# Attention products issued in threes, weighted sums in ones and twos, in a five-stage transformer kernel

**Profile.** The page is one execution under the profiler, slowest core; times in us unless marked ns, Lnnn a source line. Parts: engine busy times, 40 slices in busy tenths (PEclk is TensorE's granted clock), DMA queues, the critical chain, the costliest instruction groups (busy, mean ns, idle before and its releaser), DMA issues. The chain is left out here.

```text
span 1892.0 us, 35947 instructions
## 1 busy us (share of the span) xinstructions
PE 1452.1 (77%) x9600; PEld 1129.3 (60%) x9601; DVE 1325.3 (70%) x3840; ACT 838.7 (44%) x2128; POOL 655.1 (35%) x855
## 2 busy tenths in 40 slices
PE   3979899999877786399999918787940299999910
PEld 3968434333766564399999904444620299999910
DVE  6755577776478584688888868866850588888857
ACT  1224566665113364366666602124630366666600
POOL 0000343433205674444444400001776444444410
PEclk9989899999888898699999959998975599999965
DMA  3018434442002356544444353102562544444457
GB/s 124 1 72 261 130 96 100 97 93 43 18 11 75 117 167 206 170 127 128 128 127 124 108 210 113 65 0 76 167 222 94 173 129 128 127 126 122 119 218 246
DMA packets 167363, 229.79 MB, mean 121 GB/s; under 512 B 66070, under 2 KB 124150, under 8 KB 166134
## 3 DMA queue, kind: packets, MB, share of 16 engines
q1 hardware_dynamic: 135718, 150.22, 28.7%
q0 software_dynamic: 26112, 73.44, 11.0%
q10 hardware_dynamic: 5456, 5.25, 0.8%
HBM read 134.42 MB, written 103.28 MB: 126 GB/s over the span
## 5 line engine op out<-in xcount | busy, mean ns | idle before, releaser
L1294 POOL DMA_INDIRECT y_rows<-moe_routed_place,work x288 | 276.1, 959 | 351.5 <-DVE moe_routed_place L1349 337.6
L915 POOL DMA_INDIRECT x_slots<-moe_early_rows,moe_slot_i x224 | 218.8, 977 | 381.0 <-DVE moe_slot_i L1003 308.4
L679 DVE TENSOR_SCALAR at_w<-at_s 128x1024 f32<-128x1024 f32 x144 | 174.9, 1223 | 66.2 <-PE at_s L698 65.6
L1377 PE MATMUL moe_routed_ps_h<-moe_w_hi,moe_routed_xT_hi 128*128 x576 | 212.7, 369 | 0.0
L649 ACT ACTIVATE at_w<-at_s,threshold 128x1024 f32<-128x1024 f32 x144 | 160.6, 1116 | 88.3 <-PE at_s L698 88.3
L1369 PE MATMUL moe_routed_ps_x<-ident,moe_late_rows 128*128 128x128 f32 x384 | 77.3, 284 | 155.5 <-DMA moe_late_rows<-x_slots 150.8
L1377 PE MATMUL moe_routed_ps_h<-moe_w_hi,moe_routed_xT_lo 128*128 x576 | 187.4, 325 | 0.0
L1377 PE MATMUL moe_routed_ps_h<-moe_w_lo,moe_routed_xT_hi 128*128 x576 | 187.3, 325 | 0.0
L1394 PE MATMUL moe_routed_ps_y<-moe_w_hi,moe_routed_hT_hi 112*128 x576 | 186.3, 323 | 1.2 <-DVE moe_routed_hT_hi L1342 1.2
L1310 ACT COPY moe_routed_first<-moe_routed_ps_h 128x176 f32<-128x176 f32 x288 | 88.3, 306 | 162.3 <-PE moe_routed_ps_h L1377 162.3
L719 PE MATMUL at_o<-at_w,at_v 128*32 128x512 f32 (+3 forms) x1536 | 155.0, 499 | 0.1
(11 more groups left out here) (277 smaller groups left out, 3500.1 us busy)
## 6 DMA issues: line engine op xcount, KB each, us to landing
moe_late_rows<-x_slots SPq DMA_DIRECT2D x192, 128.0 KB, 2.2
parts<-pr_parts SPq DMA_DIRECT2D x16, 1024.0 KB, 6.1
sm_sm_combine_rows<-y_rows SPq DMA_DIRECT2D x32, 512.0 KB, 5.9
combine_rows<-y_rows SPq DMA_DIRECT2D x32, 512.0 KB, 6.8
moe_routed_place<-x_slots SPq DMA_DIRECT2D x96, 128.0 KB, 2.3
moe_w_lo<-in_w SPq DMA_DIRECT2D x64, 176.0 KB, 2.6
Q<-parts SPq DMA_DIRECT2D x96, 64.0 KB, 2.6
K<-parts SPq DMA_DIRECT2D x96, 64.0 KB, 3.4
```

The costliest lines, as they stand in the source:

```text
L679: evacuate(dve, it, k, 1, lambda out, s: nc.vector.tensor_scalar(out, s, -THRESHOLD, 0.0, ALU.add, ALU.max))
L915: self.nc.gpsimd.indirect_dma_start(out=self.x_slots[:, :], out_offset=bass.IndirectOffsetOnAxis(ap=self.slot_i[:, g, j, k:k + 1], axis=0) ...
L1294: nc.gpsimd.indirect_dma_start(out=y_dram[:, :], out_offset=bass.IndirectOffsetOnAxis(ap=dest[i % DESTS], axis=0), in_=y[i % Y_WAYS], in_o ...
L1377: last = nc.tensor.matmul(ps_h[q][:, 0:2 * HID], a[q][:, k, :], of_expert(w13[b], k, expert), start=(m == 0), stop=(m == len(terms) - 1))
```

**Timings so far.**

- median of 3 runs: 1889.67 us (1887.68 to 1899.68)
- profiled execution: 1894.12 us, span 1892.0 us
- TensorE busy in the span: 1452.1 us (77%)
- attention (first product to last division): from 200.1 to about 471 us of the span

**Computes.**

```python
N_HEAD = 16; ATTN_THRESHOLD = -0.1; EPS = 1e-06
B, T, C = x.shape            # 4, 1024, 256
...
q, k, v = (proj(Wq), proj(Wk), proj(Wv))
scores = jnp.einsum('bhqd,bhkd->bhqk', q, k) * scale
causal = jnp.tril(jnp.ones((T, T), dtype=bool))
w = jnp.where(causal, jax.nn.relu(scores - ATTN_THRESHOLD), 0.0)
w = w / (jnp.sum(w, axis=-1, keepdims=True) + EPS)
out = jnp.einsum('bhqk,bhkd->bhqd', w, v)
```

**Patch.** The two numbers that set the order, `LAG` and the three weight buffers, are replaced by an order in **turns** and six weight buffers. An item has three turns (`TURNS`) of three units, six products. A turn c issues three products, the weighted sum of one unit (3c-2), three more products, and then the weighted sums of two units (3c-1 and 3c); units below 0 are those of the item before. The transposes of an item's block 0 now stand ahead of turn 0 of the next item, those of block 1 ahead of its turn 1. ScalarE's copies and VectorE's divisions are moved to fit: the copy of block 0 comes behind the last rectification of the item, that of block 1 behind the third of the next one; the divisions come behind the first and the fourth of VectorE's in the next item. Each query block has its own small tile for the reciprocals. The work itself, every instruction's size and the choice of engines are the same.

```diff
-S_BUFS, W_BUFS, LAG = 3, 3, 2
+S_BUFS, W_BUFS = 3, 6
+TURNS = len(UNITS) // 3
...
+        def weights(p, k):
+            return w[(units * p + k) % W_BUFS]
...
-                        if k == LAG - 1 and live(it - 1, items):
+                        if k == 2 and live(it - 1, items):
                             copy_out(it - 1, 1)
-                        if k == last_of[0] + LAG and live(it, items):
+                        if k == units - 1 and live(it, items):
                             copy_out(it, 0)
...
-                        if k == LAG and live(it - 1, items):
+                        if k == 0 and live(it - 1, items):
+                            norm_heads(it - 1, 0)
+                        if k == 3 and live(it - 1, items):
                             norm_heads(it - 1, 1)
-                        if k == last_of[0] + LAG + 2 and live(it, items):
-                            norm_heads(it, 0)
...
+                def scores(it, p, first):
+
+                    if live(it, items):
+                        for n in range(first, first + S_BUFS):
+                            score(it, p, n // pairs, n % pairs)
+
+                def weigh_unit(it, p, k):
+
+                    if k < 0 and live(it - 1, items):
+                        weigh(it - 1, 1 - p, units + k, not live(it, items))
+                    if k >= 0 and live(it, items):
+                        weigh(it, p, k)
+
                 def step(u, p):
                     it = 2 * u + p
-                    for k in range(units):
-                        if live(it, items):
-                            if k == 0:
-                                pe.wait_ge(qk_loaded[p], 16 * STACK_LOADS * (u + 1))
-                            for pr in range(pairs):
-                                score(it, p, k, pr)
-                        if k == LAG and live(it - 1, items):
-                            transpose_out(it - 1, 1)
-                        if k == last_of[0] + LAG + 1 and live(it, items):
-                            transpose_out(it, 0)
-                        if k < LAG and live(it - 1, items):
-                            weigh(it - 1, 1 - p, units - LAG + k, not live(it, items))
-                        if k >= LAG and live(it, items):
-                            weigh(it, p, k - LAG)
+                    for c in range(TURNS):
+                        if c < QBLOCKS and live(it - 1, items):
+                            transpose_out(it - 1, c)
+                        if c == 0 and live(it, items):
+                            pe.wait_ge(qk_loaded[p], 16 * STACK_LOADS * (u + 1))
+                        scores(it, p, 6 * c)
+                        weigh_unit(it, p, 3 * c - 2)
+                        scores(it, p, 6 * c + 3)
+                        weigh_unit(it, p, 3 * c - 1)
+                        weigh_unit(it, p, 3 * c)
```

More of the change, by code:

```diff
@@ L585, in attend @@
         w = [sb(f"w{n}", [P, pairs, HALVES, GTOK]) for n in range(W_BUFS)]
-        o, rec = sb("o", [P, GTOK]), sb("rec", [P, GT * GH])
+        o, rec = sb("o", [P, GTOK]), [sb(f"rec{qb}", [P, GT * GH]) for qb in range(QBLOCKS)]
         ps_s = [mem.enter_context(nc.psum_tensor(f"at_s{n}", [P, HALVES, GTOK], F32)) for n in range(S_BUFS)]
@@ L591, in attend, with evacuate @@
         o_copied, oT_made, normed, rec_chain = sem("at_o_copied"), sem("at_oT_made"), sem("at_normed"), sem("at_rec_chain")
-        def evacuate(eng, it, k, pr, write):
+        def weights(p, k):
+            return w[(units * p + k) % W_BUFS]
+        def evacuate(eng, it, p, k, pr, write):
             n = pairs * k + pr
             eng.wait_ge(s_made, pairs * units * it + n + 1)
-            write(w[k % W_BUFS][:, pr, :, :], ps_s[n % S_BUFS][:, :, :]).then_inc(w_ready[pr], 1)
+            write(weights(p, k)[:, pr, :, :], ps_s[n % S_BUFS][:, :, :]).then_inc(w_ready[pr], 1)
         with nc.Block() as block:
@@ L621, in step @@
                             pool.wait_ge(w_ready[pr], units * it + k + 1)
-                            part = w[k % W_BUFS][:, pr, :, c:c + P]
+                            part = weights(p, k)[:, pr, :, c:c + P]
                             nc.gpsimd.affine_select(out=part, in_=part, compare_op=ALU.is_ge, fill=0.0, base=0,
@@ L648, in step @@
                         if live(it, items):
-                            evacuate(act, it, k, 0, lambda out, s: nc.scalar.activation(
+                            evacuate(act, it, p, k, 0, lambda out, s: nc.scalar.activation(
                                 out, s, ACT.Relu, bias=threshold))
-                        if k == LAG - 1 and live(it - 1, items):
+                        if k == 2 and live(it - 1, items):
                             copy_out(it - 1, 1)
-                        if k == last_of[0] + LAG and live(it, items):
+                        if k == units - 1 and live(it, items):
                             copy_out(it, 0)
@@ L665, in norm_heads @@
                     chain.base, chain.done = 2 * (QBLOCKS * it + qb), 0
-                    recs = rec[:, :].rearrange("p (t h) -> p t h", t=GT)
+                    recs = rec[qb][:, :].rearrange("p (t h) -> p t h", t=GT)
                     chain.link(nc.vector.tensor_scalar(recs, oT[:, :, :, HD], DEN_EPS, None, ALU.add))
@@ L678, in step @@
                         if live(it, items):
-                            evacuate(dve, it, k, 1, lambda out, s: nc.vector.tensor_scalar(
+                            evacuate(dve, it, p, k, 1, lambda out, s: nc.vector.tensor_scalar(
                                 out, s, -THRESHOLD, 0.0, ALU.add, ALU.max))
-                        if k == LAG and live(it - 1, items):
+                        if k == 0 and live(it - 1, items):
+                            norm_heads(it - 1, 0)
+                        if k == 3 and live(it - 1, items):
                             norm_heads(it - 1, 1)
-                        if k == last_of[0] + LAG + 2 and live(it, items):
-                            norm_heads(it, 0)
                 steps(dve, items, step, tail=1)
@@ L720, in weigh @@
                                                     v[p][:, kt, j * 2 * HD:(j + 1) * 2 * HD],
-                                                    w[k % W_BUFS][:, j // HALVES, j % HALVES, cols],
+                                                    weights(p, k)[:, j // HALVES, j % HALVES, cols],
                                                     start=(k == first_of[qb]), stop=(k == last_of[qb]),
```

**Effect.** The edit hardly moved the run time (-0.33%).

The changed kernel took 1888.46 us as the median of 20 runs, the kernel before 1892.53 us in 20 runs, the three of the forecast's starting point among them. The ratio is 0.9967 with a 95% interval of 0.9951 to 0.9982: about 6.2 us faster, with 3.4 to 9.3 us in the interval. The two medians taken alone lie 4.1 us apart, a ratio of 0.9978, inside that interval too. The forecast was 1884.5 from a median of 1889.67, a ratio of 0.9973. The times thus confirm a gain of some us; whether it is the 5.2 of the forecast or more, only the traces tell.

A forecast was written before the change was run, and what follows sets the result against it. TensorE was taken to set the attention's pace; three turns of 5.02, transposes 2 x 0.58 and small waits made an item 16.37 or 16.22 us against 16.63, 0.30 saved times 16, giving 1884.5 us, range 1874 to 1897.

The forecast's parts named there:

- The wait that comes in its place: Each turn's sixth product waits for ScalarE to free the third's buffer: TensorE loses 0.40 us, turn 5.02 against 4.98.
- Two sums in a row: Weighted sums of two units at a turn's end pay the 0.14 us pause once, taking 1.86 us together.
- The last item's row: Earlier trace row with the next sum's load 0.98 us after the first; read as a wait for masks, otherwise turn 5.16.
- rival A: Saving all lost: ScalarE's pair 0.11 us longer, two sums keeping their 0.14 pause, or both (1896.5 us); chance 0.27.
- Unhindered turn: A turn on TensorE if nothing else binds: 4.62 us, with 0.88 for each group of three products.
- rival B: ScalarE's wait does not show: turn 4.62 us, item 15.07, 25 us saved, kernel 1865; chance 0.06.
- Transposes: Between sums and products, 0.58 us twice an item; 2 x 0.20 of copy waits goes, about 0.05 may come back.
- VectorE: Its rectifications and divisions stay hidden by 0.5 us behind transposes; in turn 2 up to 0.1 shows; W2 waits next to nothing.
- Masks: Unit 3's masks are ready at 3.8 us in the turn, before W3 starts at 4.04: hidden by 0.2.
- Sum: Item 16.37 or 16.22 us against 16.63; 0.30 saved an item, 4.8 us in all, last item about 0.4 sooner.
- the two small waits: Additions to an item: 0.05 us for block 1's copy and 0.1 for VectorE.
- rival C: TensorE's granted clock falls to 1.2 GHz at the wait: 3.4 us a turn, 2050 us with all turns; chance 0.04.

The follow-up runs named there:

- e4: Changed kernel with ScalarE reading half of each turn's third product once more, ahead of its rectification: 1912.27 us, 1.0104 of the kernel before.
- e5: Changed kernel with ScalarE rectifying only the first half of each turn's third product from the third item on: 1880.01 us, 0.9891 of the kernel before.
- e1: Changed kernel with the transposes of turns 0 and 1 moved behind the turn's first three products: 1877.89 us, 0.9923 of the kernel before.
- e3: Kernel before, in its old order, with six weight buffers instead of three: 1894.91 us, 1.0007 of the kernel before.
- e6: e1 with the first three products of turn 2 each rectified half by ScalarE, half by VectorE: 1878.48 us, 0.9893 of the kernel before.

**Why the prediction was right, and where its sum was off.**

- *The wait that comes in its place* is where and what the prediction said: 2.72 after the first load against 2.71 in the sum, by ScalarE, and 5.00 for a turn against 5.02. TensorE loses less by it than the 0.40 of the sum, 0.30 to 0.34, because the unhindered turn is longer than the sum has it (below). e4 and e5 move ScalarE's work up and down and the turn follows.
- *Two sums in a row*: 339.69 - 337.83 = 1.86, the lower bound that was taken. The last item's row did show a wait for the masks, and neither price of the prediction's rival A came: not the 0.14 a turn that built on this row, and not the 0.11 for a longer pair on ScalarE. The Trainium skill (TensorEngine Tiling (Array Packing), section Tiling Modes) has the drain at a change of tiling mode; with 1.86 for two sums against 1.00 for one the trace agrees, since the second costs only its stream; how much of the pause is the drain no run here tells.
- *Unhindered turn*: the sum said 4.62; e5 shows 4.70 in turns 0 and 2. A group of three products takes 0.90 instead of 0.88, and a short key tile at a group's front, as in the second group of these two turns, costs 0.05 more, which the sum dropped. That made the prediction's rival B too fast, and e1's forecast too: 15.4 against 15.53.
- *Transposes*: 0.59 against 0.58, and both copy waits gone. The 0.05 that block 1's copy might bring back didn't show: copy and sums end together.
- *VectorE*: the 0.1 in turn 2 did not show either, all three turns being 5.00 or 5.01. W2 starts 337.83 - 337.41 = 0.42 after the sixth product's load, which is that product's own time, so the division was done; e5 shows that it is late by 0.2 to 0.3 once the first wait goes.
- *Masks*: those of W3 end at 337.69 + 0.77 = 338.46 (the first two of GpSimd's selects there), 3.77 after the turn's first load, where the sum had 3.8. W3's weight loads follow at 338.50, and the two sums still take their 1.86, so the masks stay hidden, as forecast.
- *Sum*: this is the step that was mis-sized. It had 16.37, or 16.22 without the two small waits, and took a saving of 0.30 an item between; measured were 16.18 and 0.44. Its turns were 0.02 too long, and neither of the two small waits (0.05 and 0.1) came. Nor did the last item end 0.4 sooner: 16 x 0.44 is 7.0, already more than the 6.9 that the stage lost. So it is 6.9 us of the stage instead of 5.2. The median was 1888.5 instead of 1884.5 mainly because more runs put the kernel before at 1892.5, 2.9 above the 1889.67 that the forecast started from; the rest is scatter.
- *Clock* (the prediction's rival C): 1.00 from 230 to 330 us; even e4, with TensorE busy 89.33 us of 100 and still for over 0.6 us in each turn, kept it:

```profile
230.00:330.00 100.00, 89.33 (x848) 40.17 (x840) 67.00 (x84) 68.23 (x79) 36.55 (x93) 1.00 0.40 87
```

The Trainium skill (TensorE: Matmul & The Clock Gate, section A second HAM failure mode: psum-queue depth-cycling) tells of a clock that swings when short idle stretches come between groups; with pauses of 0.3 to 0.7 us no run here shows that.

What the prediction had, but didn't say, is that the regrouping alone was forecast at a small loss (5.02 against 4.98) and the transposes at the gain. With that said aloud, e1 would have followed at once: work that needs no buffer belongs into the wait.

**What to carry to other kernels.**

When groups of work get larger than the pool of buffers lets them overlap, follow the buffer that is filled last in a group: the engine that empties two of them in a row sets the period, even if it is busy two thirds of the time. Before rearranging a whole order, see which of its steps waits (here a transpose for a copy), since moving that one step may give a good part of the gain (3.1 of 6.9 us here); and put work that needs none of the scarce buffers into the wait that is left. To judge changes of a few us, compare the period of the loop in the traces: it repeated to about 0.01 us from item to item, and two kernels with the same order (before and e3) both have 16.62, where whole runs scatter by more than ten.

**What was not expected of the hardware.**

Half a read costs ScalarE more than half. Three rectifications of 128x512 took 1.85 in e6 at 0.69 for each (the mean of 48), so their starts lie (1.85 - 0.69)/2 = 0.58 apart, where whole ones of 128x1024 lie 1.01 apart (the pair of the earlier trace rows less one duration); the half read in e4 pushed the next one by 0.57. By this estimate a product cut in two on ScalarE alone would take it 2 x 0.58 = 1.16, more than whole; no run tried that. In e6 VectorE takes the other half. Both engines read one product at the same time, one bank each: both groups of e6 start at 334.09.
